# A sixth dense node block, and gathered edge groups spread unevenly over the turns of a graph layer

### What does this kernel compute?

```python
xn = layernorm(x)
support = xn @ W_neighbor
neighbour = segment_sum(support[src] * edge_weight[:, None], dst, 6250)
graph = xn @ W_self + neighbour + bias
q, k, v = split(xn @ w_qkv.T)              # 8 heads of 64
k, v = instance_norm(k), instance_norm(v)  # per node and head
dots = einsum("bhnd,bhne->bhde", k, v)
mix = (q @ dots / N) @ w_out.T + b_out
x = x + graph + mix
x = x + experts(layernorm(x))              # 8 experts, top 2
```

### What does the change do?

Six blocks of 128 nodes are dense in place of five, which makes 192 windows in place of 160 and one more pass of `apply` over the 49 tiles of `support`. The gathered groups start later in the list of edges. How many groups a turn holds now depends on the stage: block 0 has four turns of four and four of three, block 1 four of three and four of two, blocks 2 to 5 eight of two; each block end keeps two. The dense blocks hold 124 groups in place of 130. A block has eight tiles of keys and values in place of nine: the one at the block end is gone, and one tile in place of four is left for the tail.

```diff
-HEAVY = 5
+HEAVY = 6
-GROUPS_TURN = 3
-GROUPS_BLOCK = GROUPS_TURN * TURNS + 2
-KV_BLOCK = TURNS + 1
+AHEAD_OF = {2: (1, 0, 1, 0, 0), 3: (1, 0, 1, 0, 1), 4: (1, 1, 1, 0, 1)}
+STAGES = ((0, 1, ((0, 4, 4), (4, 8, 3))), (1, 2, ((0, 4, 3), (4, 8, 2))), (2, HEAVY, ((0, 8, 2),)))
+GROUPS_END = 2
+GROUPS_HEAVY = sum((b1 - b0) * (sum((j1 - j0) * g for j0, j1, g in parts) + GROUPS_END) for b0, b1, parts in STAGES)
+KV_BLOCK = TURNS
 KV_TAIL = TILES - HEAVY * KV_BLOCK
-LIGHT_LEAST = -(-(HEAVY * GROUPS_BLOCK + KV_TAIL + 1) // RING)
+LIGHT_LEAST = -(-(GROUPS_HEAVY + KV_TAIL + 1) // RING)
...
+        def turns_of(eng, turn, end):
+            first = 0
+            for b0, b1, parts in STAGES:
+                per_block = sum((j1 - j0) * g for j0, j1, g in parts) + GROUPS_END
+                with eng.Fori(b0, b1) as b:
+                    at = first - b0 * per_block
+                    for j0, j1, g in parts:
+                        with eng.Fori(j0, j1) as j:
+                            turn(b, j, b * per_block + j * g + (at - j0 * g), g)
+                        at += (j1 - j0) * g
+                    end(b, b * per_block + at)
+                first += (b1 - b0) * per_block
...
 # TensorE; VectorE and ScalarE likewise
-                with pe.Fori(0, HEAVY) as b:
-                    with pe.Fori(0, TURNS) as j:
-                        keys_values(kt)
-                        sum_group(*three[0])
-                        sum_window(W, *four[0])
-                        sum_window(W, *four[1])
-                        sum_group(*three[1])
-                        sum_window(W, *four[2])
-                        sum_window(W, *four[3])
-                        add_dots(kt)
-                        sum_group(*three[2])
-                    keys_values(b * KV_BLOCK + TURNS)
-                    wait_apart(pe, (evicted, ...), (apply_added, b + 1))
-                    for hi in halves[0]:
-                        apply(b, hi)
-                    sum_group(*two[0])
-                    for hi in halves[1]:
-                        apply(b, hi)
-                    pe.wait_ge(sup_used, b * TILES + TILES + STREAM)
-                    pe.sem_inc(applied, 1)
-                    add_dots(b * KV_BLOCK + TURNS)
-                    sum_group(*two[1])
+                def turn(b, j, i, g):
+                    keys_values(kt)
+                    groups = iter(groups_from(i, g))
+                    four = windows_of(pe, W)
+                    for q in range(PER_TURN):
+                        if AHEAD_OF[g][q]:
+                            sum_group(*next(groups))
+                        sum_window(W, *four[q])
+                    add_dots(kt)
+                    if AHEAD_OF[g][PER_TURN]:
+                        sum_group(*next(groups))
+                def end_block(b, i):
+                    sum_group(*two[0])
+                    wait_apart(pe, (evicted, ...), (apply_added, b + 1))
+                    for hi in halves[0]:
+                        apply(b, hi)
+                    sum_group(*two[1])
+                    for hi in halves[1]:
+                        apply(b, hi)
+                    pe.wait_ge(sup_used, b * TILES + TILES + STREAM)
+                    pe.sem_inc(applied, 1)
+                turns_of(pe, turn, end_block)
```

More of the change, by code:

```diff
@@ L47 @@
 MASK = 2 ** 20 - 1
-assert TILES % STREAM == 0 and KV_TAIL > 0
+assert TILES % STREAM == 0 and KV_TAIL == 1
 NKEY = TILES * P
@@ L793, in root @@
                                          scale=1.0 / DH).then_inc(kv_std, 1)
[L795 to L811, removed]
+                def turn(b, j, i, g):
+                    W = b * PER_BLOCK + j * PER_TURN
+                    kt = b * KV_BLOCK + j
+                    four = windows_of(act, W)
+                    select_source(*four[0])
+                    select_source(*four[1])
+                    square(kt)
+                    evict(b, 0, W, j)
+                    select_source(*four[2])
+                    evict(b, 1, W, j)
+                    root(kt)
+                    select_source(*four[3])
+                    evict(b, 2, W, j)
+                    evict(b, 3, W, j)
+                turns_of(act, turn, lambda b, i: None)
                 with act.Fori(HEAVY * KV_BLOCK, TILES) as kt:
@@ L930, in normalise, with turn @@
                             ALU.mult).then_inc(kvn_ready, 1)
[L932 to L947, removed]
+                def turn(b, j, i, g):
+                    kt = b * KV_BLOCK + j
+                    W = b * PER_BLOCK + j * PER_TURN
+                    groups = iter(groups_from(i, g))
+                    four = None
+                    for q in range(PER_TURN):
+                        if AHEAD_OF[g][q]:
+                            select_node(*next(groups))
+                        if q == 0:
+                            four = windows_of(dve, W)
+                        select_place(j, *four[q])
+                        if q == 1:
+                            head_sums(kt)
+                    normalise(kt)
+                    if AHEAD_OF[g][PER_TURN]:
+                        select_node(*next(groups))
+                def end_block(b, i):
+                    two = groups_from(i, GROUPS_END)
                     select_node(*two[0])
-                    head_sums(b * KV_BLOCK + TURNS)
-                    normalise(b * KV_BLOCK + TURNS)
                     nc.vector.tensor_scalar(all_keys, all_keys, -float(NKEY), None, ALU.add).then_inc(v2, 1)
@@ L955, in _ @@
                     dve.wait_ge(v2, b + (step.n + 1))
+                turns_of(dve, turn, end_block)
                 with dve.Fori(HEAVY * KV_BLOCK, TILES) as kt:
-                    one = groups_from(kt + HEAVY * (GROUPS_BLOCK - KV_BLOCK), 1)
+                    one = groups_from(kt + (GROUPS_HEAVY - HEAVY * KV_BLOCK), 1)
                     select_node(*one[0])
@@ L960, in _ @@
                     normalise(kt)
-                with dve.Fori(HEAVY * GROUPS_BLOCK + KV_TAIL, within(dve.snap((ROUNDS - r0) * RING), LIGHT_LEAST * RING, GROUPS)) as i:
+                with dve.Fori(GROUPS_HEAVY + KV_TAIL, within(dve.snap((ROUNDS - r0) * RING), LIGHT_LEAST * RING, GROUPS)) as i:
                     one = groups_from(i, 1)
@@ L1046, in apply, with turn, end_block @@
                                      start=(hi == 0), stop=(hi == TILES - 1)).then_inc(sup_used, 1)
-                with pe.Fori(0, HEAVY) as b:
-                    with pe.Fori(0, TURNS) as j:
-                        W = b * PER_BLOCK + j * PER_TURN
-                        kt = b * KV_BLOCK + j
-                        keys_values(kt)
-                        three = groups_from(b * GROUPS_BLOCK + j * GROUPS_TURN, GROUPS_TURN)
-                        four = windows_of(pe, W)
-                        sum_group(*three[0])
-                        sum_window(W, *four[0])
-                        sum_window(W, *four[1])
-                        sum_group(*three[1])
-                        sum_window(W, *four[2])
-                        sum_window(W, *four[3])
-                        add_dots(kt)
-                        sum_group(*three[2])
-                    two = groups_from(b * GROUPS_BLOCK + TURNS * GROUPS_TURN, 2)
-                    keys_values(b * KV_BLOCK + TURNS)
+                def turn(b, j, i, g):
+                    W = b * PER_BLOCK + j * PER_TURN
+                    kt = b * KV_BLOCK + j
+                    keys_values(kt)
+                    groups = iter(groups_from(i, g))
+                    four = windows_of(pe, W)
+                    for q in range(PER_TURN):
+                        if AHEAD_OF[g][q]:
+                            sum_group(*next(groups))
+                        sum_window(W, *four[q])
+                    add_dots(kt)
+                    if AHEAD_OF[g][PER_TURN]:
+                        sum_group(*next(groups))
+                def end_block(b, i):
+                    two = groups_from(i, GROUPS_END)
+                    sum_group(*two[0])
                     wait_apart(pe,
@@ L1074, in _ @@
                     pe.sem_inc(applied, 1)
-                    add_dots(b * KV_BLOCK + TURNS)
-                    sum_group(*two[1])
[L1077 to L1082, removed]
+                turns_of(pe, turn, end_block)
+                one = groups_from(GROUPS_HEAVY, 1)
                 keys_values(TILES - 1)
@@ L1085, in _ @@
                 add_dots(TILES - 1, True)
-                with pe.Fori(HEAVY * GROUPS_BLOCK + KV_TAIL, within(pe.snap((ROUNDS - r0) * RING), LIGHT_LEAST * RING, GROUPS)) as i:
+                with pe.Fori(GROUPS_HEAVY + KV_TAIL, within(pe.snap((ROUNDS - r0) * RING), LIGHT_LEAST * RING, GROUPS)) as i:
                     one = groups_from(i, 1)
```

### What did one profiled run look like?

One profiled execution on the slowest core, in us unless ns is written; L12 is line 12 of the kernel. 1 busy time (PEld: TensorE's weight loads), 2 busy tenths in 40 slices (PEclk: granted clock), 3 DMA queues, 4 the chain that ended last, 5 costly groups with the idle time before them and its releaser, 6 DMA issues. The chain is left out here.

```text
span 3300.9 us, 60147 instructions
## 1 busy us (share of the span) xinstructions
PE 2497.4 (76%) x11706; PEld 1966.1 (60%) x11707; DVE 1381.5 (42%) x3467; ACT 832.4 (25%) x2530; POOL 1499.8 (45%) x1632
## 2 busy tenths in 40 slices
PE   5566766776665766667667777777858999999998
PEld 3344544544453554445445554544647999999997
DVE  6654544434443244442444244442665222222222
ACT  2233322213222121221222112110114333333332
POOL 3534343344444355554556455553011455455554
PEclk9777887887776878878887888778968999999999
DMA  6412121332222322224222422234580222222222
GB/s 217 128 44 60 52 62 57 102 95 65 65 65 70 116 80 84 79 81 126 79 83 84 141 80 80 84 94 126 172 299 14 37 35 37 36 36 37 35 37 32
DMA packets 163687, 272.80 MB, mean 83 GB/s; under 512 B 29868, under 2 KB 120364, under 8 KB 163308
## 3 DMA queue, kind: packets, MB, share of 16 engines
q0 software_dynamic: 76640, 186.99, 21.5%
q1 hardware_dynamic: 79392, 74.26, 7.1%
q10 hardware_dynamic: 7600, 10.96, 1.1%
HBM read 232.65 MB, written 39.45 MB: 82 GB/s over the span
## 5 line engine op out<-in xcount | busy, mean ns | idle before, releaser
L740 POOL DMA_INDIRECT big<-support_d,big x1088 | 1038.6, 955 | 1125.7 <-PE psBB L1007 703.7
L1002 PE MATMUL psBB<-big 128*128 (+1 forms) x2176 | 607.0, 430 | 158.6 <-issue 102.5
L1002 PEld LDWEIGHTS psBB<-big 128*128 128x128 f32 x2176 | 452.5, 217 | 302.5 <-issue 236.2
L912 DVE TENSOR_SCALAR R_<-big 128x196 f32 x768 | 346.0, 473 | 490.4 <-issue 255.8
L896 DVE TENSOR_SCALAR big<-big 128x128 f32 x1088 | 304.6, 357 | 366.3 <-issue 159.2
L1021 PE MATMUL psD<-R_,xn 128*128 128x196 f32 x840 | 248.1, 439 | 167.4 <-issue 83.1
L1485 POOL DMA_INDIRECT out<-accs,sidx x104 | 236.6, 2275 | 291.9 <-DVE accs L1559 277.7
L1021 PEld LDWEIGHTS psD<-R_,xn 128*128 128x128 f32 x840 | 179.2, 247 | 208.5 <-issue 204.9
L1021 PE MATMUL psE<-R_,xn 128*128 128x196 f32 x696 | 217.0, 460 | 109.6 <-issue 78.7
L1031 PE MATMUL psA<-big 128*128 128x512 f32 x392 | 228.1, 735 | 37.7 <-issue 37.7
L1021 PEld LDWEIGHTS psE<-R_,xn 128*128 128x128 f32 x696 | 159.8, 263 | 137.3 <-issue 134.1
(11 more groups left out here) (276 smaller groups left out, 2751.7 us busy)
## 6 DMA issues: line engine op xcount, KB each, us to landing
big<-support_d SPq DMA_DIRECT2D x140, 128.0 KB
big<-support_d,big POOLq DMA_INDIRECT x1088
big<-w POOLq DMA_DIRECT2D x16, 1024.0 KB, 12.9
sup_s_<-support_d SPq DMA_DIRECT2D x105, 128.0 KB
big<-xnT_d SPq DMA_DIRECT2D x98, 128.0 KB, 4.1
accs<-x ACTq DMA_DIRECT2D x7, 896.0 KB, 11.2
out<-accs SPq DMA_DIRECT2D x7, 896.0 KB, 11.3
xnT_d<-xT SPq DMA_DIRECT2D x25, 128.0 KB, 1.8
```

What stands on the lines that cost most here:

```text
L740: nc.gpsimd.indirect_dma_start(out=G[:, s, t, :], out_offset=None, in_=support_d, in_offset=bass.IndirectOffsetOnAxis(ap=idxs[:, s * GT + ...
L912: nc.vector.tensor_scalar(R[:, s * UNROLL + t, :].rearrange("p (h d) -> p h d", d=WIDE), places, key[:, c], wts[:, c], ALU.is_equal, ALU.m ...
L1002: nc.tensor.matmul(psBB[:, bank, 0:D], S[:, t, :], G[:, bass.ds(slot, 1), t, :].rearrange("p a d -> p (a d)"), start=(t == 0), stop=(t == ...
```

### How fast was the old version?

| | before |
|---|---|
| time, median of 3 | 3300.36 us (3289.14 to 3336.03) |
| profiled execution: time, span | 3302.71 us, 3300.9 us |
| TensorE matmul busy | 2497.4 us (76%) |
| weight load busy | 1966.1 us (60%) |
| VectorE busy | 1381.5 us (42%) |
| ScalarE busy | 832.4 us (25%) |
| GpSimd busy | 1499.8 us (45%) |
| mean granted TensorE clock | 0.849 |
| gathers (L740) | 1088, mean 955 ns |
| R tiles (L912) | 768, mean 473 ns |

### Did it help?

The edit cost 0.7% of the run time.

| | before | after |
|---|---|---|
| time, median of 31 runs | 3300.57 us | 3325.63 us (3318.72 to 3341.31) |
| ratio to before | | 1.007, 95% interval 1.0057 to 1.0084 |
| profiled span | 3300.9 us | 3320.7 us |
| end of the graph stage | 2334.8 us | 2357.1 us |
| gathers | 1088 | 1024 |

The account below looks back on a forecast made before the run. No engine was taken as full; groups were costed by their share of TensorE's in-order chain, with VectorE's one-hot tiles feeding it, not by gathers. Block changes and tail summed to about +4 us: 3304 us, range 3262 to 3342.

Parts of the forecast that it names:

- a balance of a 300 us block against what leaves the others: Graph stage: new block 5 costs +291 us, block 0 +28; blocks 1 to 4 and the tail give back; together about +4.
- Turns of two groups: Dense blocks: a late turn of three groups, 39.4 us, less its third group of 8.9 us, should take 30.5 us.
- Blocks 1 to 4 and the tail: Graph stage: block 1 -43 us, blocks 2, 3 and 4 together -235 us, the tail -37 us.
- the block end: End of each dense block: loses its key-value tile, 7.2 us with dots; the old end of 53.2 us becomes about 47.
- Block 0 (+42.0 instead of +28): First dense block: gains four groups, +35.6 us, and loses a key-value tile, -7.2 us; about +28 us.
- block 5 (+300.5 instead of +291): New sixth dense block: eight turns of 30.5 us, 244 us, and an end of about 47 us; +291 us.
- The way to a faster end: Dense turns: less VectorE and GpSimd work cuts turns to 28 us, 90 us over 36 turns, time 3214; over 2% faster 0.09.
- the gathers limit block 0: Block 0's four-group turns might run gather-bound, eight gathers taking about 10 us, adding 20 to 40 us; over 2% slower 0.05.

Follow-up runs that it names:

- the old order alone put back in the changed kernel: Changed kernel with apply's first half right behind the dots, group one between the halves, group two behind apply; still no key-value tile there: 3300.76 us, 0.9995 of before.
- the three orders timed together: Beside the kernel before, 3298.02 us: changed kernel again 3314.3 us; changed kernel with group two behind apply 3308.67; with both groups inside apply 3308.89.

### Why the prediction came out as it did

The forecast was 3304 us, from 3262 to 3342, and within 2% of before; 3325.63 was measured, 1.007 times before. The time lay in the range, and the mechanism held as far as it was a balance of a 300 us block against what leaves the others. The point was 22 us too low, and that it wasn't further off is in part luck: ends of blocks 58 us dearer than forecast stand against turns 40 us cheaper.

**The main cause of the loss.** A sixth dense block costs 300.5 us in the trace, and block 0 with four groups more 42.0; shorter turns in blocks 1 to 4 (282.9) and the tail (37.3) give back 320.2. The 22.3 us left come with the order of work at the block ends, where one gathered group now stands ahead of `apply` and one between its halves, and none behind: with the old order alone put back in the changed kernel the time was 3300.76 us beside 3299.39 for the kernel before, a ratio of 0.9995 (0.9972 to 1.0017), where the change had 1.007 (1.0057 to 1.0084). Run again on another chip, the changed kernel had 1.0034 (1.0003 to 1.0065), so the order costs about 0.4 to 0.75%. The two orders weren't timed together on one chip, and by the second ratio of the changed kernel the intervals overlap. The traces agree: with the old order the ends are 5.5 us shorter each.

**Turns of two groups were right.** One was put at 30.5 us, from a turn of three less its third group of 8.9; the first seven of each of blocks 2 to 5 took 26 to 37 us, 30.4 on the mean. In an experiment that took 16 groups out of the turns of blocks 0 and 1, each gave back 9.1 us.

**Blocks 1 to 4 and the tail were right in sum**: -282.9 and -37.3 us against -278 and -37. In blocks 1 to 4 this hides the dearer ends: block 1 alone, whose old turns took 41 to 58 us and not the 39.4 of the late turn that was read, gave back 20 us more in its turns than forecast.

**The term that was mis-sized is the block end.** "The old end with its tile took 53.2 us, without it about 47": this subtracted a tile and left the rest as it was. In the trace the end of block 5 took 60 us from the dots on. From the last window to the next key-value tile, ends of blocks 1 to 4 went from 62.6 to 55.5 us on the mean, 7.0 less where the sum took off 16.1, for the turn's third group and the tile. Block 0 (+42.0 instead of +28) and block 5 (+300.5 instead of +291) carry the miss openly. The diff showed that a group now stood ahead of `apply` and the other inside it, and the prediction costed both like the old ones. The order explains 33 of the 58 us by which the ends were too dear; with the old order put back they were still 25 us above the forecast in sum, and what holds these wasn't looked for.

**What the new order does.** Two costs show in the traces.

- The first group stands right behind the dots of the last turn, uncovered. In the last block it ran from 2273.95 to 2283.1, 9 us for 16 passes which take 3.7 us when the one-hot tiles S are ready. From the dots to the first product of `apply`, blocks 1 to 5 took 9.0 us on the mean; with the old order put back at most 1.1. The group waits for VectorE's S tiles, which here came singly, 1.4 to 2.1 us apart, where eight took 2.3 us under the old order. Why they came so slowly isn't shown.
- `apply` itself gets longer though one group stands between its halves in either order. With the new order in the kernel before, which keeps its key-value tile and whose first group is covered (3.6 us), `apply` took 47.1 us on the mean against 42.3, and 18.0 GpSimd instructions, nearly all gathers, fell into it against 13.2, at about the same GB/s. The ends rose by 4.9 us, so the missing key-value tile is not the reason; the time rose only to 1.0019 (0.9992 to 1.0045), since the tail gave 12 us back.

Moving the second group alone from inside `apply` to behind it shortened the ends by 5.4 us each but the kernel by only 5.6 us in all (3308.67 against 3314.3 us, overlapping intervals), since the turns grew.

**The way to a faster end didn't come**: turns of 28 us through less work for VectorE and GpSimd. Turns stayed near 30. **Nor did the gathers limit block 0**: its second to fourth turns, of four groups, took 68.7, 65.6 and 67.2 us against 61.0, 58.2 and 53.9 before, 9.5 us more for a group, near the 8.9 of a group elsewhere, and from 150 to 420 us of the span GpSimd still waited 102 us for a slot.

**Still open.** How the cost divides between the two groups was not settled: the three orders timed together lie within 6 us, less than their intervals. Why turns grow when the ends shrink wasn't found; the growth lies in the first turn behind each end. That the extra gathers slow the stream of support tiles is argued from the rows; no run took the gathers away. The sixth block itself is neither shown to pay nor to cost: five blocks in the new arrangement had 1.004 (1.0005 to 1.0074).

### What carries over to other kernels?

Work that stands at a seam between stages is costed by what covers it, not by its own time: the same group of 16 matmul passes took 3.7 us where the producer had run ahead and 9 us in the last block, where it hadn't. What moves also sets when other transfers start: a group ahead of a stream that DMA feeds frees a slot, and its gathers fall into the stream. When a diff both removes a piece and reorders its neighbours, cost the seam anew from its first instruction to its last, and check that in the trace by one fixed pair of marks in both kernels. Gathered work that can be spread into turns with other work is cheaper there (9 us) than bare at the end (12 us), as long as it isn't the gather that limits.

### What did the runs show of the hardware?

- A bare tail of gathered groups ran at 12.2 us a group, with two groups in every turn of all six blocks: GpSimd issued the eight gathers of a group 1.25 us apart (0.95 us busy and 0.30 between), and TensorE, busy 126 of 219 us, was granted a clock of 0.67, a mix of 1.2 and 2.4 GHz, where the dense stage of the changed kernel (busy 1548 of 2207 us) had a mean of 0.81 and the stages behind it (889 of 963 us) 0.96. The Trainium skill, "TensorE: Matmul & The Clock Gate", Part 1, says that the throttled clock is the default and that activity releases it. By that rule, the trace agrees: of these three stretches the one with the idlest TensorE has the lowest clock.
- A group of 3.7 us set in the midst of a stream of 49 loads and matmuls made the stretch about 8 us longer (43 to 45 us against 35 to 37), and eight more gathers of 128 KB fell into it.
- With one group inside in both, the stretch took 42.3 us with 13.2 GpSimd instructions in it and 47.1 us with 18.0, at 173 and 171 GB/s.
- The kernel before took 3259 us on one chip and 3298 to 3301 on others, more than the whole effect studied. Nor do ratios carry over exactly: both groups inside `apply` had 0.9956 (0.993 to 0.9982) of before on one chip and 1.002 (0.9981 to 1.0058) on another.
